# A post-norm state-space and quantized feed-forward layer on eight cores: the work of GpSimd in the first two stages put on VectorE and ScalarE

**Trace summary.** How to read it: one execution, slowest core, us unless ns; L and a number is a source line. 1 busy time by engine, 2 the same in 40 slices (tenths; PEclk the granted TensorE clock), 3 DMA queues, 4 the chain that set the end, 5 groups by cost and what they waited for, 6 DMA issues and landing times.

```text
span 2362.8 us, 31230 instructions; the slowest of 8 cores (2337.5 to 2362.8 us)
## 1 busy us (share of the span) xinstructions
PE 2132.7 (90%) x9615; PEld 949.8 (40%) x9664; DVE 1517.6 (64%) x2134; ACT 805.8 (34%) x1028; POOL 686.7 (29%) x502
## 2 busy tenths in 40 slices
PE   5788898889678889898979898989999999999998
PEld 2334343334233334343434343434444444444443
DVE  0477676777564876767676867556666666566664
ACT  1255555565444344443535443421101011010101
POOL 1374655647500321313030303011222212221221
PEclk9899999999899899999999999999999999999999
DMA  9556567675775354545636352873434343343432
GB/s 149 141 147 191 153 185 202 181 213 158 208 250 152 113 150 138 141 145 143 161 123 162 125 163 80 268 213 133 179 125 170 142 168 144 150 162 130 182 125 98
DMA packets 205810, 375.89 MB, mean 159 GB/s; under 512 B 75472, under 2 KB 143056, under 8 KB 197200
## 3 DMA queue, kind: packets, MB, share of 16 engines
q1 hardware_dynamic: 184816, 285.02, 37.1%
q0 software_dynamic: 12128, 55.32, 10.5%
q10 hardware_dynamic: 8704, 33.56, 3.6%
HBM read 222.86 MB, written 158.07 MB: 161 GB/s over the span
## 4 chain that ended last, share of the span: by engine, by line
PE 60%; DVE 12%; DMA 8%; issue 8%; POOL 7%; SPq 4%; ACT 1%; DVEq 0%; POOLq 0%; ACTq 0%; another core or an unknown queue 0%
PE ps L263 5%; POOL z L928 5%; PE ps L397 5%; PE ps L383 5%; PE ps L388 5%; PE ps L416 5%; PE ps L403 5%; PE ps L411 5%; PE ps L375 5%; SPq L1076 4%; PE ps L342 3%; DVE hqt L648 3%; PE ps L351 3%; PE ps L358 3%; DMA hqs<-hqt 3%
## 5 line engine op out<-in xcount | busy, mean ns | idle before, releaser
L993 POOL TENSOR_TENSOR r<-x1l,b2r 128x1024 f32<-128x1024 bf16 x64 | 169.7, 2673 | 705.4 <-DMA x1l<-x1s 583.0
L263 PE MATMUL ps<-wo,z 128*128 128x512 bf16 x940 | 215.8, 383 | 62.3 <-POOL z L928 32.2
L928 POOL TENSOR_TENSOR z<-zt,xd 128x512 bf16<-128x512 f32 x128 | 171.5, 1355 | 273.9 <-DVE zt L540 265.2
L275 PE MATMUL ps<-xb,wg 128*128 128x512 bf16 x938 | 224.5, 382 | 7.9 <-ACT sg L799 6.8
L872 ACT ACTIVATE rsd<-mv,c_eps 128x2 f32<-128x2 f32 x32 | 9.5, 295 | 607.2 <-DVE mv L704 607.2
L342 PE MATMUL ps<-raw,w1w 128*128 128x512 f16 x512 | 139.6, 397 | 71.6 <-DVE hqt L656 71.6
L866 ACT ACTIVATE snc<-ps,b1o 128x512 f32<-128x512 f32 x128 | 87.9, 687 | 266.5 <-PE ps L358 266.5
L263 PEld LDWEIGHTS ps<-wo,z 128*128 128x128 bf16 x960 | 91.6, 98 | 186.5 <-issue 85.0
L644 DVE TENSOR_TENSOR hqt<-ps,snb 128x512 f16<-128x512 f32 x128 | 88.2, 689 | 114.3 <-PE ps L342 114.3
L481 DVE TENSOR_TENSOR r<-ps,xt 128x512 f32<-128x512 f32 x128 | 86.3, 684 | 104.0 <-PE ps L263 54.4
L648 DVE TENSOR_SCALAR hqt<-hqt 128x2048 f16<-128x2048 f16 x128 | 135.3, 1057 | 26.1 <-DVE hqt L644 22.6
(11 more groups left out here) (156 smaller groups left out, 3702.4 us busy)
## 6 DMA issues: line engine op xcount, KB each, us to landing
hqs<-hqt SPq DMA_DIRECT2D x128, 512.0 KB, 3.3
hr<-hqs SPq DMA_DIRECT2D x32, 2048.0 KB, 8.5
xt<-xtm SPq DMA_DIRECT2D x64, 512.0 KB, 5.4
out_d<-r ACTq DMA_DIRECT2D x32, 1024.0 KB, 4.0
xb<-xfm POOLq DMA_DIRECT2D x16, 1024.0 KB, 9.7
w1f<-w_d SPq DMA_DIRECT2D x16, 1024.0 KB, 5.9
x1s<-x1st SPq DMA_DIRECT2D x64, 256.0 KB, 5.2
xqs<-t SPq DMA_DIRECT2D x64, 256.0 KB, 5.2
```

Source lines behind the costliest of these rows:

```text
L263: mm = E.matmul(ps[2 + (16 * u + 8 + j) % 3][:, :], zz[:, k, (j // 2) * 128:(j // 2 + 1) * 128], wo[:, k, (j % 2) * 512:(j % 2 + 1) * 512] ...
L275: mm = E.matmul(ps[5 + i % 3][:, :], wg[:, k, e * 128:(e + 1) * 128], x[:, k, :], start=(k == 0), stop=(k == DC - 1))
L928: E.tensor_tensor(out=zz[:, e, :], in0=zt[i % 2][:], in1=xd[i % 4][:], op=ALU.add).then_inc(sem["zp"], 1)
L993: E.tensor_tensor(out=r2[n % 3][:, blk, :], in0=x1l[:, blk, :], in1=b2r[:], op=ALU.add).then_inc(sem["xi"], 1)
```

**Timings so far.**

| What | Before |
|---|---|
| median time of 3 runs (lowest, highest) | 2372.1 us (2363.86, 2663.13) |
| the profiled execution: its time, span of its slowest core | 2364.32 us, 2362.8 us |
| busy over the span: TensorE, VectorE, ScalarE, GpSimd | 90%, 64%, 34%, 29% |
| 450 to 550 us (stage 1), busy of 100 us: TensorE, VectorE, ScalarE, GpSimd | 89.54, 73.94, 52.03, 61.43 |
| 700 to 750 us (into stage 2), busy of 50 us: TensorE, VectorE, ScalarE, GpSimd | 41.11, 25.02, 25.99, 0.60 |
| 950 to 1150 us (stage 2), busy of 200 us: TensorE, VectorE, ScalarE, GpSimd | 180.21, 147.72, 87.77, 48.43 |
| 1900 to 2100 us (stage 3), busy of 200 us: TensorE, VectorE, ScalarE, GpSimd | 200.00, 125.78, 23.73, 47.68 |
| stage 1: VectorE's BATCH_NORM_STATS2 over 512 elements (L493) | 683 ns, 8 for a tile |
| stage 1: ScalarE's pass over 128x1024 (L790) | 1226 ns, 4 for a tile |
| stage 1: GpSimd's z part over 128x512 (L928) | 1356 ns, 8 for a tile |

**Reference program.**

```python
# x: (16, 4096, 1024) float32
u, gate = split(x @ W_in.T)                        # 2 x 1024
b_t  = u @ W_state.T                               # 128 states
dt   = min(softplus(u @ W_dt.T + b_dt), 10)
decay = clip(exp(-dt * (softplus(A_log) + 1e-4)), 0, 1)
h[t] = decay[t] * h[t-1] + (1 - decay[t]) * b_t[t]
y    = h @ W_C.T
z    = y * silu(gate) + x * D
x1   = layernorm(x + z @ W_out.T)                  # no scale or shift
q(v, w, f) = clip(round(v * 2**f), -2**(w-1), 2**(w-1) - 1) / 2**f
hid  = relu(q(q(x1, 8, 4) @ q(w1, 8, 6).T + q(b1, 8, 6), 8, 4))    # 4096
ffn  = q(hid, 8, 4) @ q(w2, 8, 6).T + q(b2, 8, 6)
out  = layernorm(x1 + ffn)
```

**Change tried.** GpSimd computes nothing in stages 1 and 2. z is one VectorE operation for each part (x times D plus y times gate), without the tile for x times D. The sum of each residual row comes out of the VectorE operation that forms the residual, the sum of squares out of a ScalarE pass (Square) over each block; eight statistics operations and four aggregations for a tile go, and a few operations on 4 columns give mean and variance. The sums of w1 in stage 1 and of the activations in stage 2 are VectorE's. GpSimd's own queue reloads the ten parts of w1, the first four before the last parts are stored; SyncE's queue stores a part of w1 after the stores of x1 and not ahead of them, and the broadcast of b2 is loaded at the tenth body. TensorE's waits at the start of a round of stage 2 are for single quarters. The last block of stage 3 is normed and stored in two halves, and the first one waits for the last two parts of w2 later.

```diff
...
-                if 0 <= v:
+                if v >= 0:
                     E.wait_ge(sem["rsdv"], v + 1)
-                    E.scalar_tensor_tensor(out=nmr[:, v % 2, :], in0=mv[:, v % 2, :, 0], scalar=-1.0,
-                                           in1=rsd[:, v % 2, :], op0=ALU.mult, op1=ALU.mult
-                                           ).then_inc(sem["nmv"], 1)
+                    E.tensor_tensor(out=nmr[:, v % 2, :], in0=negm[:, v % 2, :], in1=rsd[:, v % 2, :],
+                                    op=ALU.mult).then_inc(sem["nmv"], 1)
...
                             if b >= 4:
                                 E.wait_ge(sem["t16v"], b - 3)
                         E.wait_ge(sem["wo_mm"], 8 * u + j + 1)
-                        E.tensor_tensor(out=r1[b % 4][:, eh * 512:(eh + 1) * 512], in0=ps[2 + q % 3][:, :],
-                                        in1=xt[b % 3][:, eh * 512:(eh + 1) * 512],
-                                        op=ALU.add).then_inc(sem["r1v"], 1)
...
-                        if j >= 2 and u < NT - 1:
-                            E.wait_ge(sem["r1v"], 8 * u + j - 1)
-                            E.bn_stats(out=st[:, (j - 2) // 2, (j % 2) * 6:(j % 2 + 1) * 6],
-                                       in_=r1[(4 * u + (j - 2) // 2) % 4][:, eh * 512:(eh + 1) * 512]
-                                       ).then_inc(sem["bns"], 1)
...
+                        E.scalar_tensor_tensor(out=r1[b % 4][:, eh * 512:(eh + 1) * 512], in0=ps[2 + q % 3][:, :],
+                                               scalar=1.0, in1=xt[b % 3][:, eh * 512:(eh + 1) * 512],
+                                               op0=ALU.mult, op1=ALU.add,
+                                               accum_out=sm[:, u % 2, m, eh:eh + 1]).then_inc(sem["r1v"], 1)
...
+                        if j == 5:
+                            E.wait_ge(sem["w1q"], 2 * g + 2)
+                            E.tensor_tensor(out=wd[:, S1, :], in0=w1h[:, 3, :], in1=wd[:, A22, :],
+                                            op=ALU.add).then_inc(sem["w1d"], 1)
+                            E.tensor_tensor(out=wd[:, S3, :], in0=wd[:, A11, :], in1=w1h[:, 3, :],
+                                            op=ALU.subtract).then_inc(sem["w1d"], 1)
...
+
+                        i = 8 * t + e - 1
+                        if e == 1 and t >= 1:
+                            E.wait_ge(sem["wo_mm"], 8 * t)
+                        E.wait_ge(sem["ztv"], i + 1)
+                        E.scalar_tensor_tensor(out=z[:, e - 1, :], in0=xb[t % 3][:, e - 1, :],
+                                               scalar=vec[:, 1 + e:2 + e], in1=zt[i % 2][:],
+                                               op0=ALU.mult, op1=ALU.add).then_inc(sem["zv"], 1)
+                    if e == 3 and 0 <= u < NT - 1:
+
+                        E.wait_ge(sem["r1v"], 8 * u + 8)
+                        E.tensor_tensor(out=msq[:], in0=sm[:, u % 2, :, 0], in1=sm[:, u % 2, :, 1],
+                                        op=ALU.add).then_inc(sem["smv"], 1)
...
+                    if e == 5 and 0 <= u < NT - 1:
+                        E.wait_ge(sem["mqv"], t)
+                        E.wait_ge(sem["sqv"], 4 * t)
+                        E.scalar_tensor_tensor(out=var[:], in0=ssq[:, u % 2, :], scalar=1.0 / D, in1=msq[:],
+                                               op0=ALU.mult, op1=ALU.subtract).then_inc(sem["varv"], 1)
...
+                for i in range(4):
+
+                    if n < NB and s + 1 < NS and g == min(g0 + 4 + i, NG - 1):
+                        rw, tw = raw[(s + 1) % 2], tt[(s + 1) % 2]
+                        if i == 0 and s >= 1:
+                            E.wait_ge(sem["p4"], NG * s)
+                        E.wait_ge(sem["rq"], 4 * s + 8)
...
+                        E.tensor_tensor(out=tw[:, i], in0=(rw[:, 0, 4:8] if i == 3 else rw[:, 1, 4:8] if i else
+                                                           rw[:, 1, 0:4]),
+                                        in1=(rw[:, 0, 0:4], tw[:, 0], rw[:, 1, 0:4], tw[:, 1])[i],
+                                        op=ALU.subtract).then_inc(sem["tc"], 1)
...
+                    if 0 <= t - 1 < NT - 1 and e <= 0:
...
+                        u, m = t - 1, e + 3
+                        b = 4 * u + m
+                        E.wait_ge(sem["r1v"], 2 * b + 2)
+                        if b >= 1:
+                            E.wait_ge(sem["sqv"], b)
+                        E.activation(out=sq[:], in_=r1[b % 4][:], func=AF.Square,
+                                     accum_out=ssq[:, u % 2, m:m + 1]).then_inc(sem["sqv"], 1)
...
-            for n in range(NC):
+            for n in range(NC - 1):
                 E.wait_ge(sem["ag2"], 2 * n + 2)
...
+            n = NC - 1
+            for blk in (1, 0):
+                E.wait_ge(sem["ag2"], 2 * NC - blk)
+                E.activation(out=rsd[:, n % 2, blk:blk + 1], in_=mv[:, n % 2, blk, 1:2], func=AF.Sqrt,
+                             bias=c_eps[:]).then_inc(sem["sd2"], 1)
...
+                E.dma_start(out=out_g[n][:, blk, :], in_=r2[n % 3][:, blk, :]).then_inc(sem[f"d_out{n % 3}"], 16)
...
-            E.wait_ge(sem["d_vec"], 16)
-            for t in range(NT + 1):
-                if t >= 1:
-
-                    g = t - 1
-                    wd = w1w[g].rearrange("p a k c -> p a (k c)") if g < RES else w1o
-                    E.wait_ge(sem["w1q"], 2 * g + 2)
-                    E.tensor_tensor(out=wd[:, S1, :], in0=w1h[:, 3, :], in1=wd[:, A22, :],
-                                    op=ALU.add).then_inc(sem["w1d"], 1)
-                    E.tensor_tensor(out=wd[:, S3, :], in0=wd[:, A11, :], in1=w1h[:, 3, :],
...
-                zz = z2 if t == NT - 1 else z
-                for e in range(-4, DC):
-                    if e == 0:
...
-                        i = 8 * t + e
-                        E.wait_ge(sem["ztv"], i + 1)
-                        E.wait_ge(sem["xdv"], i + 1)
-                        E.tensor_tensor(out=zz[:, e, :], in0=zt[i % 2][:], in1=xd[i % 4][:],
-                                        op=ALU.add).then_inc(sem["zp"], 1)
-                    if e + 4 < DC:
...
-                        E.tensor_scalar(out=xd[i % 4][:], in0=xb[t % 3][:, e + 4, :],
-                                        scalar1=vec[:, 6 + e:7 + e], scalar2=1.0,
-                                        op0=ALU.mult, op1=ALU.mult).then_inc(sem["xdv"], 1)
...
+            for t in range(NT - 3):
+                E.wait_ge(sem["zv"], 8 * t + 8)
+                E.wait_ge(sem["g_mm"], 8 * t + 8)
+                E.wait_ge(sem["bt_mm"], t + 1)
+                E.dma_start(out=xb[t % 3][:], in_=xfm[t + 3]).then_inc(sem[f"d_xb{t % 3}"], 16)
...
+            E.wait_ge(sem["y_mm"], 8 * NT)
+            E.wait_ge(sem["zv"], 8 * NT)
+            E.wait_ge(sem["d_w1s"], 16 * (12 - RES))
+            for g in (8, 9, 10, 11, 6, 7, 12, 13, 14, 15):
+                if g == 6:
+                    E.wait_ge(sem["wo_mm"], 2 * NBLK)
+                    E.wait_ge(sem["d_w1s"], 16 * (NG - RES))
+                E.dma_start(out=w1w[g].rearrange("p a k c -> p a (k c)"), in_=w1s[g]
+                            ).then_inc(sem[f"d_w1r{g}"], 16)
...
-                if g == (13 if s == 0 else 10) and s + 1 < NS:
-                    rw, tw = raw[(s + 1) % 2], tt[(s + 1) % 2]
-                    E.wait_ge(sem["rq"], 4 * s + 7)
-                    if s >= 1:
-                        E.wait_ge(sem["p4"], NG * s)
-                    E.tensor_tensor(out=tw[:, 0], in0=rw[:, 1, 0:4], in1=rw[:, 0, 0:4],
-                                    op=ALU.subtract).then_inc(sem["tcp"], 1)
...
-                if RES <= u < NT:
-                    E.wait_ge(sem["w1d"], 4 * t)
-                    E.dma_start(out=w1s[u], in_=w1o.rearrange("p a c -> p (a c)")).then_inc(sem["d_w1s"], 16)
...
+                if RES <= u < NT:
+                    E.wait_ge(sem["w1d"], 4 * t)
+                    E.dma_start(out=w1s[u], in_=w1o.rearrange("p a c -> p (a c)")).then_inc(sem["d_w1s"], 16)
...
-            E.wait_ge(sem["y_mm"], 8 * NT)
-            E.wait_ge(sem["ztv"], 8 * NT)
-            E.wait_ge(sem["zp"], 8 * NT)
-            E.wait_ge(sem["d_w1s"], 16 * (NG - RES))
-            for g in (8, 9, 10, 11, 6, 7, 12, 13, 14, 15):
-                if g == 6:
-                    E.wait_ge(sem["wo_mm"], 2 * NBLK)
-                E.dma_start(out=w1w[g].rearrange("p a k c -> p a (k c)"), in_=w1s[g]
-                            ).then_inc(sem[f"d_w1r{g}"], 16)
-            E.wait_ge(sem["d_b2s"], 16)
-            E.dma_start(out=b2r[:], in_=b2s.rearrange("p j -> (p j)").rearrange("(o e) -> o e", o=1)
-                        .broadcast_to([128, D])).then_inc(sem["d_b2r"], 16)
...
+                if n == 9:
+                    E.wait_ge(sem["d_b2s"], 16)
+                    E.wait_ge(sem["sqv"], 4 * NT)
+                    E.dma_start(out=b2r[:], in_=b2s.rearrange("p j -> (p j)").rearrange("(o e) -> o e", o=1)
```

(148 more changed lines are left out.)

203 lines of the change are left out of this document (78 added, 125 removed).

**Forecast.** TensorE was taken to bound all three stages, waiting in the first two for VectorE, and VectorE for GpSimd. Gains of 55 + 25 + 45 + 2 = 127 us from 2372 gave about 2245 us, range 2195 to 2300 us.

**Effect.** Faster: a run takes 5.3% less time than it did.

The kernel after takes 2251.03 us (median of 4 runs, 2241.62 to 2605.7) against 2375.93 us before; the ratio is 0.9471, 95% interval 0.9432 to 0.951. That is 125 us less. One run of each kernel (2605.7 and 2663.13 us) fell in a slower state of the chip, with a lower TensorE clock on some cores, and the ratio leaves it out.

A forecast was written before the change was run, and what follows sets the result against it.

The forecast's parts named there:

- The stall of the tiny operation of the norm: Stage 1, norm over 4 columns: 5.07 us on the chain, VectorE held up by GpSimd, to shrink to a fraction of a microsecond.
- Stage 1 was to give 3.7 us a tile: Stage 1: of 5.1 us waiting in a 37.97 us tile, 3.7 us goes; over 15 tiles, 55 us.
- Stage 2 was to give 45 us in seven rounds: Stage 2: VectorE's own sums fit between the bodies, ending waits beside GpSimd's sums; 7 rounds, 45 us.
- about 7 us for the activation sums of a round: Stage 2: VectorE passes of 4.05 us while GpSimd forms the activation sums cost about 7 us a round.
- The wait around the transposing loads: Stage 2: the other part of TensorE's 37.5 us of waiting for VectorE in 57 bodies; it stays.
- The junction of stages 1 and 2: A hidden body's store takes 21.02 us behind w1's reloads; another queue and an earlier start for those give 25 us.
- Stage 3: The end of stage 3 gives perhaps 2 us.
- The way to a slower end: Stage 1: ScalarE's squares (4.9 us) and VectorE's z (5.5 us) both on the tile's path; about 2427 us; chance of slower 0.02.

**Why the prediction was right in the sum, and wrong in its parts.**

The time was forecast at 2245 us with a range of 2195 to 2300 us, and 2251 us were measured. The main cause of the gain is that GpSimd's computing held up VectorE's operations on SBUF, and TensorE waits for VectorE. The largest single part is shown by a run: with only the four activation sums of each round of stage 2 put back on GpSimd, the kernel was 78 us slower than the kernel after, out of 125 us gained (some 6 us of the 78 in stage 1, which that edit does not touch); TensorE's wait for VectorE in the seven later rounds rose from 5.5 to 53.1 us, against 57.0 us before, and VectorE passes of 0.69 us took 4.03 and 4.35 us beside GpSimd operations of 4.05 and 4.50 us.

The Trainium skill, "SBUF — State Buffer", section "Who interferes with whom", gives this as a rule: VectorE in a two-port mode, or with two inputs from SBUF against a GpSimd operation that reads SBUF, and GpSimd contend for one pair of ports, and the one that comes second is blocked outright. The traces agree with it: 0.69 us became 4.04 us for a pass within SBUF, and the operation that reads PSUM kept its 0.68 us.

Point by point:

- **The stall of the tiny operation of the norm** (5.07 us on the chain in a tile) was read as VectorE held up by GpSimd and forecast to vanish. It did, to 0.07 us on the chain. This step was right: in the kernel before itself the same operation took 0.16 us at 651.73 us, where GpSimd was idle. No run undid it alone.
- **Stage 1 was to give 3.7 us a tile, 55 us in all.** It gave 30 us up to the fifteenth tile, and only 1.2 us a tile in the eleven from the fourth on (37.36 to 36.16 us); this step failed. (The tile that it read took 37.97 us, 5.1 us above its matmuls; the mean tile took 37.36 us, 4.5 us above them.) The waiting did go where the forecast said, but a new wait came in its place. The reload of x for a later tile, which GpSimd's queue used to issue some 9 us before a tile's start, now stands behind a wait for the last part of z and is issued right at the start (0.3 us behind it), together with the stores of the normed rows. ScalarE waits for these stores' buffers, VectorE for ScalarE, TensorE for VectorE: 7.69 us of a store stood on the chain of one tile, and ScalarE's waits for the buffers of the normed rows, from 160 to 520 us on the slowest core, were 40.9 us in place of 8.3. Proof by a run: with the reload held back until the tile's projection was done, nothing else changed, these waits fell to 7.5 us, the eleven tiles fell from 36.16 to 33.20 us each, near the 32.9 us of their matmuls, and the whole to 2219.8 us. From the 37.36 us of before that is 4.2 us a tile, so the forecast of 3.7 us was near the worth of the removed waits, and 3.0 us was lost to the collision. The forecast had counted the engines in a tile and not asked when the transfers would start.
- Beside this, 17 us of stage 1's gain came ahead of the fourth tile, which the forecast had not singled out. Before, the chain of the first tile has 25.75 us of w1's load, for which ScalarE waited ahead of the gate's activations; the change puts that pass of the first tile behind them, and the interval between the steps of the second and third tile fell from 32.76 to 23.30 us. The next interval, which has the stall of the tiny operation already, fell from 42.0 to 33.8 us. This is read from the traces, not tried.
- **Stage 2 was to give 45 us in seven rounds, at about 7 us for the activation sums of a round.** The mechanism was right, the size too small. The later seven rounds gave 71 us, 67.2 of them in the three bodies at the sums, as a mean over the cores: six of these rounds form sums, so 11.2 us a round. The first round's sums are worth another 6.4 us, by the run with the sums put back. The forecast had counted the waits alone, and these were 7.8 us a round (47.0 us in six rounds). What it left out is the clock: behind a wait of 5.66 us the granted clock was 0.52 of full speed, the lower of its two levels (1.2 GHz in place of 2.4), and four matmuls took 1.87 us in place of 0.86. The three groups of matmuls behind the waiting place, 444 in each, kept TensorE busy for 356.9 us before and 342.3 us after, 14.6 us, or 2.4 us a round. Waits and clock are the slowest core's, and some 1 us a round is not accounted for. The wait around the transposing loads, which was forecast to stay, did so nearly: the four bodies there gave 4.7 us in seven rounds.
- **The junction of stages 1 and 2 was to give 25 us** by the reloads of w1 on a queue of their own, begun earlier; this term was too large. The first round gave 20.7 us, but 6.4 us of that are its sums, and the stretch ahead of it lost 6.4 us: 7.9 us are left. A run bears this out: with the reloads put back on SyncE's queue, behind the last part of w1, the first round was 11.1 us longer, the store on its chain 20.78 us in place of 11.99 us, and the stretch ahead 3.5 us shorter, 7.6 us in all. So the forecast took the whole store for the price, and 12.34 us of it stayed on the chain; and the moved reloads cost the end of stage 1 some 3.5 of the 6.4 us. Why it lost the rest stays open.
- **Stage 3** was given 2 us and gained 6; both its start and the halved last block changed, and the two were not told apart.
- The way to a slower end, ScalarE's squares and VectorE's z both on the tile's path, did not come: with the reload of x moved away, tiles of 33.20 us hold all of it. The squares took 1053 ns and their readout 186 ns, four in a tile.

So the sum came out by luck: 25 us too much in the tiles of stage 1 and 17 us too much at the junction stood against 33 us too little at the sums of stage 2 (77.5 us with the first round's 6.4) and 4 us too little in stage 3.

**What to carry to other kernels.**

Before giving GpSimd work because it is idle, look at the durations of VectorE's operations while it works: one VectorE operation whose length follows GpSimd's shows the price, and it is paid by whoever waits for VectorE. After taking an engine's work away, ask for each transfer that it issues what now releases it, and what else starts in that moment; a single wait that issues a load 14 us later in a tile of 35 us was worth 31 us here. And when a wait of TensorE is priced, add the matmuls that run at the lower clock behind it.

**What the runs showed of the hardware.**

- A blocked VectorE operation can wait for more than one GpSimd operation: the one over 4 columns sat from 432.05 to 437.12 us behind the rest of one part of z, a whole part and three sums of 1.14 us that followed without a gap, and ran in the first gap of 0.14 us. It need not: at 580.62 us the same operation was through in 0.53 us, at the change from one part of z to the next, and a VectorE pass of stage 2 (992.51 to 996.55 us) got in between two GpSimd sums that followed without a gap (at 995.96 us). What decides it was not found.
- When a load starts can matter more than how long it takes. With the reload issued at the tile's start the eleven tiles took 35.6 to 36.8 us by core; with it issued 14 us later they took 33.2 us on all eight, though its own median landing rose from 9.0 to 14.5 us. In 380 to 560 us of the kernel after, the reload's queue moved 720 packets in 17.2% of the engines' time and the stores' queue 10206 in 50.8%, which works out at 0.69 and 0.14 us a packet (16 engines, 180 us).
- The Trainium skill, "DMA: Bandwidth & Descriptors", section "Queues, rings and completion order", says that a DMA engine takes turns between its queues packet by packet. That a short packet then waits behind a long one is inferred from it; no run here varied the packets.
